# Attention on one core: the third step pair's score matmuls between its transposed scores, and two of ScalarE's copies at later steps

**Profile.** One profiled execution on the slowest core, in us unless ns is written; L12 is line 12 of the kernel. 1 busy time (PEld: TensorE's weight loads), 2 busy tenths in 40 slices (PEclk: granted clock), 3 DMA queues, 4 the chain that ended last, 5 costly groups with the idle time before them and its releaser, 6 DMA issues. The chain is left out here.

```text
span 2166.3 us, 26155 instructions
## 1 busy us (share of the span) xinstructions
PE 1919.6 (89%) x8776; PEld 1332.7 (62%) x8776; DVE 1250.5 (58%) x2679; ACT 799.1 (37%) x1524; POOL 475.8 (22%) x624
## 2 busy tenths in 40 slices
PE   6978999999865999669979999999859999999996
PEld 4564544545655777437855554544738888888885
DVE  5565677777685444365335677777654444544443
ACT  2144556555152555232005556566042121221110
POOL 0002233442322333100002334331401111111111
PEclk9987999999986999889988999999989999999998
DMA  7103334334452566771022443342430000000002
GB/s 290 44 12 87 79 88 102 84 80 105 167 204 102 189 213 205 284 293 36 1 50 48 103 93 78 88 105 71 170 136 1 30 30 30 15 15 29 30 1 78
DMA packets 67244, 209.21 MB, mean 97 GB/s; under 512 B 13744, under 2 KB 14384, under 8 KB 62256
## 3 DMA queue, kind: packets, MB, share of 16 engines
q1 hardware_dynamic: 60880, 187.18, 28.5%
q0 software_dynamic: 6240, 20.45, 2.9%
HBM read 105.09 MB, written 35.39 MB: 65 GB/s over the span
## 5 line engine op out<-in xcount | busy, mean ns | idle before, releaser
L1037 ACT ACTIVATE at_pt<-bank 128x512 f32<-128x512 f32 (+3 forms) x768 | 324.6, 496 | 240.2 <-PE bank L964 239.4
L1073 DVE CUSTOM_DVE_ANT_0 bank<-bank,neg_row 128x128 f32<-128x128 f32 (+3 forms) x512 | 242.1, 513 | 160.9 <-PE bank L929 160.6
L929 PE MATMUL bank<-at_ks,at_qs 96*128 96x512 f32 (+3 forms) x768 | 266.0, 389 | 52.9 <-DMA at_ks<-at_kh 32.4
L954 PE MATMUL bank<-at_pt,at_ve 128*64 128x512 f32 (+3 forms) x1536 | 295.0, 506 | 0.0
L964 PE MATMUL bank<-at_qs,at_ks 128*128 128x512 f32 (+3 forms) x768 | 269.9, 391 | 28.2 <-ACT at_pt L1037 25.6
L964 PEld LDWEIGHTS bank<-at_qs,at_ks 128*128 128x128 f32 x768 | 141.2, 194 | 173.6 <-issue 75.3
L863 POOL TENSOR_SCALAR_AFFINE_SELECT at_pt<-at_pt 128x256 f32<-128x256 f32 x256 | 104.1, 406 | 521.4 <-ACT at_pt L1037 519.3
L929 PEld LDWEIGHTS bank<-at_ks,at_qs 96*128 96x128 f32 x768 | 149.3, 199 | 104.1 <-issue 32.7
L1882 PE MATMUL bank<-h_l1b_hi,ffn_whi 128*128 128x512 f32 x512 | 200.0, 391 | 9.8 <-DVE h_l1b_lo L2010 9.8
L1882 PE MATMUL bank<-h_l1b_lo,ffn_whi 128*128 128x512 f32 x512 | 199.9, 390 | 0.0
L1882 PE MATMUL bank<-h_l1b_hi,ffn_wlo 128*128 128x512 f32 x512 | 199.7, 390 | 0.0
(11 more groups left out here) (315 smaller groups left out, 3452.8 us busy)
## 6 DMA issues: line engine op xcount, KB each, us to landing
moe_wo<-in_L_ffn_wo SPq DMA_DIRECT2D x39, 512.0 KB, 4.1
at_qs<-at_qh SPq DMA_DIRECT2D x128, 128.0 KB, 2.3
at_ks<-at_kh SPq DMA_DIRECT2D x128, 128.0 KB, 2.3
wmod<-in_L_wmod SPq DMA_DIRECT2D x12, 1024.0 KB, 11.6
at_ks<-at_kl SPq DMA_DIRECT2D x64, 128.0 KB, 2.3
at_qs<-at_ql SPq DMA_DIRECT2D x64, 128.0 KB, 2.3
k_l<-at_res SPq DMA_DIRECT2D x64, 128.0 KB, 2.4
moe_wi<-in_L_ffn_wi SPq DMA_DIRECT2D x8, 1024.0 KB, 7.9
```

The costliest lines, as they stand in the source:

```text
L929: nc.tensor.matmul(bank(n, u)[:, 0:cols], qs[n % 2][0:3 * HD, a, q * P:(q + 1) * P], ks[n % 2][0:3 * HD, a, c * QC:c * QC + cols], start=T ...
L954: mm = nc.tensor.matmul(POD[c][64 * a:64 * a + 64, at:QC], ve[p][:, tb, a, :], pt[s % PTS][:, a, at:QC], start=(tb == 0), stop=(tb == 4 * ...
L1037: nc.scalar.activation(pt[s % PTS][:, a, at:QC], PS2[u % 3][:, at:QC], ACT.Exp).then_inc(s_exp, 1)
L1073: nc.vector.tensor_tensor_reduce(out=here, in0=here, in1=t.neg_row[:, QC - n:QC], scale=-1.0, scalar=3e38, op0=ALU.add, op1=ALU.min, accum ...
```

**Starting point.**

| | before |
|---|---|
| median of 3 runs | 2170.91 us (2170.59 to 2171.13) |
| the profiled execution's own time | 2168.07 us |
| its span | 2166.3 us |
| mean granted TensorE clock | 0.943 |
| TensorE matmul busy (PE) | 1919.6 us, 89% |
| VectorE busy (DVE) | 1250.5 us, 58% |
| ScalarE busy (ACT) | 799.1 us, 37% |
| GpSimd busy (POOL) | 475.8 us, 22% |

**Task.**

```python
scores = jnp.einsum('bhsl,bhtl->bhst', q_lat, c) * (1.0 / np.sqrt(L))
mask = jnp.tril(jnp.ones((Sx, Sx), dtype=bool))
scores = jnp.where(mask, scores, -jnp.inf)
w = jax.nn.softmax(scores, axis=-1)
oh = jnp.einsum('bhst,bhtd->bhsd', w, v)
```

**Modification.** In pair 2 (h = 2, steps 4 and 5) the wait for the next item's DMAs stands behind the first `score2` and no longer behind the fourth, and one `score1` follows each `score2`, as in pairs 3, 4 and 5. The copy of the previous item's second half (`store(*prev, 1)`) moves from step 1 to step 3, behind `rows`. The copy of the own first half (`store(i, p, 0)`) moves from step 5 to step 7.

```diff
                     for s in (2 * h, 2 * h + 1):
                         for a in range(HP):
                             score2(i, p, s, a)
-                            if ahead and AHEAD[h - 1]:
+                            if nxt is not None and AHEAD[h] and not AHEAD[h - 1] and s == 2 * h and a == 0:
+                                pe.wait_ge(s_st[nxt[1]], nxt[0] * (16 * DMAS) + 16 * DMAS)
+                            if ahead:
                                 score1(*ahead.pop(0))
-                    if nxt is not None and AHEAD[h] and not AHEAD[h - 1]:
-                        pe.wait_ge(s_st[nxt[1]], nxt[0] * (16 * DMAS) + 16 * DMAS)
                     for m, u in ahead:
                         score1(m, u)
```

```diff
-                    if s == 1 and prev is not None:
-                        store(*prev, 1)
                     if s == 2 * TURN_OWN + 1:
                         rows(i, p, 1)
-                    if s == 3 + LAG:
+                        if prev is not None:
+                            store(*prev, 1)
+                    if s == 5 + LAG:
                         store(i, p, 0)
```

**After the run.** Change in run time: -0.59%.

| | before | after |
|---|---|---|
| median | 2171.02 us (2170.59 to 2171.56, 4 runs) | 2157.20 us (2156.14 to 2158.67, 4 runs) |
| ratio | | 0.9941, 95% interval 0.9926 to 0.9957 |
| the profiled execution, span | 2168.07 us, 2166.3 us | 2157.92 us, 2156.2 us |
| both attentions, first to last transposed score | 369.98 + 370.91 = 740.9 us | 365.84 + 365.38 = 731.2 us |
| all 30 pairs 2 with tiles computed ahead | 119.8 us | 113.3 us |

The kernel became 13.8 us faster; the interval of the ratio spans 9.3 to 16.1 us. Of the 10.1 us between the two profiled spans, 9.7 us lie in the attentions. A pair is measured here from its first transposed score (line 964) to that of the next pair; the sums are taken from the starts in the traces. The rest of the span hardly differs (1425.4 us before, 1424.9 us after).

The account below looks back on a forecast made before the run. The prediction took TensorE as the attention's busiest engine, with pair 2 held back by VectorE's late first tile. Gains of 7 us there and 1 us from ScalarE's copies gave 2171 minus 8, 2163 us, range 2156 to 2171 us.

Parts of the forecast that it names:

- VectorE idles 0.45 us in pair 2, and the interleave gives that back: Pair 2: VectorE idles 0.45 us before its first score tile; interleaving recovers that less a little for DMAs, 0.4 us.
- Items with p = 0 (the first of each two that share one i) gain nothing: Pair 2: beside GpSimd's cast the multiply takes 1.53 instead of 0.69 us; six items per attention gain nothing.
- About 18 other items gain 0.4 us each, 7 us in all: Pair 2: about nine items per attention, 18 in all, gain 0.4 us each from the interleave, 7 us.
- The DMAs' wait behind one score costs no more than the gain: Pair 2: last DMA lands 0.7 us after the first score; waiting that long costs no more than the gain.
- ScalarE's copies are worth 1 us: Attentions: ScalarE's two copies move into time in which it waits for TensorE anyway; 1 us over both attentions.
- The sum gave 8 us: Whole kernel: 7 us from pair 2 and 1 us from ScalarE's copies, 2171 minus 8, 2163 us.

**Why the prediction was right in direction and short in size.**

The main cause of the measured 13.8 us is the interleave of the matmuls in pair 2 (steps 4 and 5) of an item: VectorE gets its first score tile before it would fall idle. With the interleave alone the kernel ran at 0.9954 of the kernel before (10 us less) and its attentions took 730.9 us, against 740.9 us before and 731.2 us with the whole change. With ScalarE's two copies moved alone it ran at 0.9989, with an interval that holds 1. The 13.8 us and the 10 us have overlapping intervals, and an undisturbed item (one whose DMAs land early, whose multiply no cast slows, and which runs at the higher clock) takes 22.40 us in both, against 22.95 us before. In the profiled executions the change took 9.7 us from the attentions: 6.5 us in the pairs 2, 3.9 us in the pairs 1, less 0.7 us elsewhere. TensorE's clock has no part in that: the granted clock fell to its lower level for 3.4 us five times in the attentions before, and five times after.

- **VectorE idles 0.45 us in pair 2, and the interleave gives that back: right, and a little more came.** In an undisturbed item the first score tile now starts about 0.5 us into the pair instead of 1.6 us, VectorE goes from its multiply straight to the maxima, and the fourth tile, which needs the first tile's bank, starts 0.47 us earlier. Pair 2 fell from 3.68 to 3.23 us, and to 3.15 us with the interleave alone. So the interleave is worth 0.53 us to such an item, where the prediction took 0.4 us.
- **Items with p = 0 (the first of each two that share one i) gain nothing, because GpSimd's cast slows VectorE's multiply: right for the cause, too coarse in the count.** The prediction counted six items per attention with both multiply and cast. Six have the multiply, but the last item has no cast, so five have both; of these ten, seven had a slowed multiply before. The 12 pairs 2 with p = 0 and a multiply together took 0.4 us more than before. With casts and subtraction cut to 8 columns in both kernels, the same 12 pairs gained 3.8 us from the change.
- **About 18 other items gain 0.4 us each, 7 us in all: the sum was near, its parts were not.** The pairs 2 together gained 6.5 us. The first three items of each attention have no multiply in pair 2, and gained 4.1 us in six pairs, 0.9 us in some. The 12 items with p = 1 and a multiply gained only 2.9 us, not 4.8, as some of their DMAs landed late. That the parts met near 7 us was luck.
- **The DMAs' wait behind one score costs no more than the gain: wrong for part of the items.** The prediction took one landing, 0.7 us into the pair. In the changed kernel the first tile came 0.4 to 2.2 us into the pair, and where it came later than 1.6 us, in four pairs, the pair took 4.0 to 4.9 us (one of them, 4.88 us, had taken 4.93 us before). With the tiles of pair 2 reading operands that were there already, the pairs 2 took 6.4 us less than with the change, and the attentions 4.9 us less.
- **ScalarE's copies are worth 1 us: near as a net amount, but by a path that the prediction did not see.** It held that the copies only move into time in which ScalarE waits. In fact the copy of the previous item's half had stood ahead of the exponentials of step 2, and these held back TensorE's fourth transposed score in pair 1: with that copy moved alone, pair 1 fell from 3.42 to 3.29 us. In 29 of 32 items it fell by 0.12 to 0.13 us, and in one by 0.28. Yet beside the interleave this gain is worth nothing that shows: the undisturbed item takes 22.40 us with the interleave alone and with both, since pair 2 then ends by VectorE's chain (reciprocals, multiply, maxima). With the interleave alone the multiply starts 4.12 us behind the start of pair 1, with both 4.08 us.

The sum gave 8 us, where 13.8 us were measured, with 9.3 us as the near end of the interval. In the terms of the sum, too small were the gain of an undisturbed item (0.4 instead of 0.53 us) and that of the items without a multiply (0.4 instead of about 0.7 us); against them stood the late landings, which the prediction priced at almost nothing and which took part of the gain back. Not all of the difference is explained. The two profiled executions differ by 10.1 us, and on another chip the kernel before ran between 2163.4 and 2175.3 us in 21 executions, so 3 to 4 us of the 13.8 us may be scatter of whole executions; no trace separates them.

What moves a DMA landing within the pair was not tried. In the four latest pairs of the changed kernel either the last issue began late (0.7 us before the pair instead of 1.9 us, twice), or the first tile followed the start of that issue by 3.7 and 4.1 us instead of 2.4 us. Why some of TensorE's waits in pair 2 were followed by a stretch at the lower clock and others not is open too.

**What to carry to other kernels.**

When two engines pass work through a small ring of banks, look at the step where the order of issue puts one engine's work in a block behind the other's: the idle time of the consumer just before the first tile (0.45 us here) is about what an interleave gives back (0.53 us). Then follow each gain to the next limit in the same item, since two changes that each shorten a stage need not add: here a copy that shortened pair 1 by 0.13 us was worth nothing once pair 2 ended by VectorE. When a wait moves up, put the spread of its landings into the sum, not one landing. And before the totals of two profiled executions are compared, look at the granted clock in both: here one stretch of 3.4 us at the lower level was worth more than the change brings to two items.

**What the runs showed of the hardware.**

VectorE's multiply and GpSimd's casts do not run side by side at their full pace here. Alone, the two multiplies of a pair 2 take 0.69 us; with two casts beside them they took 2.25 us and ended at 280.55, 0.28 us after the second cast (279.04 plus 1.23); that cast took 1.23 us where the first took 1.04. With casts of 8 columns no single multiply of a pair 2 took over 0.46 us, where the longest took 1.25 us before. The Trainium skill, "SBUF — State Buffer", section "Who interferes with whom", says that a VectorE instruction with two SBUF inputs contends with a GpSimd instruction that reads SBUF, and that the ports they share are an exclusive lock; the trace agrees, with each of the two multiplies ending about 0.3 us behind a cast. The maxima of 128 columns, which read their scores in PSUM, took 0.28 to 0.33 us, with GpSimd at work beside them or not.

TensorE's granted clock fell to the lower level (1.2 instead of 2.4 GHz) for 3.4 us at several places inside the attentions, each time behind a wait of TensorE in pair 2: with the change in five items of 32, with the interleave alone in three. An item whose two multiplies were slowed took 25.2 to 25.4 us with such a stretch and 23.9 us without one. With the casts at 8 columns there was none, though single pairs still took up to 4.20 us by late DMAs.

The 12 DMAs of an item (128 KB each by the profile's page) are issued one after another at 0.6 us each. In the changed kernel the last one landed 2.3 to 2.5 us after its issue in 21 of 28 items and up to 4.0 us after it in the others. This tail, or an issue that began 1.2 us late, is what made the earlier wait cost time.
